# Causal attention on one core: three score banks, one output bank, and row maxima that travel in two halves

**Profile.** How to read it: one execution, slowest core, us unless ns; L and a number is a source line. 1 busy time by engine, 2 the same in 40 slices (tenths; PEclk the granted TensorE clock), 3 DMA queues, 4 the chain that set the end, 5 groups by cost and what they waited for, 6 DMA issues and landing times. The chain is left out here.

```text
span 4452.5 us, 60226 instructions
## 1 busy us (share of the span) xinstructions
PE 3362.7 (76%) x19964; PEld 2068.6 (46%) x19964; DVE 2433.4 (55%) x5376; ACT 1646.7 (37%) x3220; POOL 1171.0 (26%) x1367
## 2 busy tenths in 40 slices
PE   6899999699889999989889899952551787762352
PEld 3343443488634444368734444431451555542352
DVE  3666665222387766532277767738324666668421
ACT  0454556133245555633235555620111322220110
POOL 5324231122311111132311111100673111210474
PEclk8999999799989999989979999965675698985676
DMA  5323231100143323100042323230674000021477
GB/s 127 55 41 72 37 65 16 42 0 0 47 69 52 73 44 58 16 1 0 10 85 59 65 43 66 30 113 24 153 162 119 0 1 0 0 90 47 114 159 180
DMA packets 224217, 260.03 MB, mean 58 GB/s; under 512 B 28144, under 2 KB 180848, under 8 KB 223344
## 3 DMA queue, kind: packets, MB, share of 16 engines
q1 hardware_dynamic: 199408, 219.32, 21.9%
q0 software_dynamic: 24576, 37.77, 4.8%
HBM read 168.98 MB, written 86.84 MB: 57 GB/s over the span
## 5 line engine op out<-in xcount | busy, mean ns | idle before, releaser
L617 DVE TENSOR_REDUCE attn_m<-attn_ps_a 128x1 f32<-128x512 f32 (+3 forms) x1920 | 1113.5, 628 | 337.0 <-PE attn_ps_a L470 172.7
L551 ACT ACTIVATE attn_probs<-attn_ps_s 128x512 f32<-128x512 f32 (+2 forms) x1920 | 991.2, 556 | 604.5 <-PE attn_ps_s L404 591.6
L404 PE MATMUL attn_ps_s<-attn_qs,attn_ks 99*128 99x512 bf16 (+3 forms) x2304 | 694.4, 333 | 132.0 <-ACT attn_probs L551 121.0
L467 PE MATMUL attn_ps_a<-attn_ks,attn_qs 96*128 96x512 bf16 (+3 forms) x2304 | 737.3, 342 | 51.1 <-DMA attn_ks<-stacks 23.7
L365 POOL TENSOR_SCALAR_AFFINE_SELECT attn_probs<-attn_probs 128x512 f32<-128x512 f32 x384 | 248.6, 650 | 1459.7 <-ACT attn_probs L551 1451.5
L404 PEld LDWEIGHTS attn_ps_s<-attn_qs,attn_ks 99*128 99x128 bf16 x2304 | 198.1, 97 | 596.4 <-ACT attn_probs L551 442.2
L422 PE MATMUL attn_ps_o<-attn_probs,attn_v_aug 128*32 128x512 f32 (+3 forms) x4608 | 453.7, 513 | 13.3 <-POOL attn_probs L365 13.3
L467 PEld LDWEIGHTS attn_ps_a<-attn_ks,attn_qs 96*128 96x128 bf16 x2304 | 229.6, 100 | 198.7 <-DVE attn_m L617 81.5
L470 PE MATMUL attn_ps_a<-causal_q,ident_b 128*128 128x128 bf16 x1536 | 320.3, 227 | 0.0
L819 POOL TENSOR_TENSOR mlp_mid_lo<-mlp_whole,mlp_mid_hi 128x512 fp32r<-128x512 f32 x128 | 164.3, 1289 | 394.0 <-ACT mlp_mid_hi L836 394.0
L422 PEld LDWEIGHTS attn_ps_o<-attn_probs,attn_v_aug 128*32 128x32 f32 x4608 | 123.1, 112 | 245.6 <-issue 171.7
(11 more groups left out here) (276 smaller groups left out, 6323.3 us busy)
## 6 DMA issues: line engine op xcount, KB each, us to landing
stacks<-attn_cq SPq DMA_DIRECT2D x96, 384.0 KB, 2.4
attn_qs<-stacks SPq DMA_DIRECT2D x288, 128.0 KB, 4.2
attn_ks<-stacks SPq DMA_DIRECT2D x288, 128.0 KB, 6.7
moe1e_w_gu<-in_gate_up SPq DMA_DIRECT2D x64, 192.0 KB, 3.1
moe2e_w_gu<-in_gate_up SPq DMA_DIRECT2D x64, 192.0 KB, 3.2
moe_rows<-moe_rows SPq DMA_DIRECT2D x16, 640.0 KB, 3.9
moe_sums<-moe_zeros SPq DMA_DIRECT2D x2, 4224.0 KB, 16.0
moe_sums<-x_res SPq DMA_DIRECT2D x2, 4096.0 KB, 16.0
```

Of the source, the lines that this page charges most:

```text
L404: mm = nc.tensor.matmul(bank[:, w * i:w * i + w], ks[r][0:KALL, h, 128 * kt:128 * kt + 128], qs[r][0:KALL, h, q0:q0 + w], start=True, stop ...
L467: mm = nc.tensor.matmul(bank[:, w * i:w * i + w], qs[r][0:KSUM, h, 128 * qt:128 * qt + 128], ks[r][0:KSUM, h, k0:k0 + w], start=True, stop ...
L551: nc.scalar.activation(to, of, ACT.Exp, scale=DH ** -0.5).then_inc(p_ready, 1)
L617: nc.vector.tensor_reduce(to, of, AX.X, ALU.max, negate=False).then_inc(mine(u), 1)
```

**Starting point.**

| what | value |
| --- | --- |
| time, median of 3 runs (lowest to highest) | 4448.02 us (4445.38 to 4461.94) |
| profiled execution: own time, span | 4454.18 us, 4452.5 us |
| granted TensorE clock, mean over the span | 0.868 |
| busy over the span: PE, DVE, ACT, POOL | 76%, 55%, 37%, 26% |
| score matmuls (L404), from first to last of the three layers | 109.2 to 2924.7 us, with two MLP layers between |
| slice 1444 to 1555 us (second attention layer): PE, DVE, ACT, POOL busy | 101.17, 81.83, 62.72, 16.07 us; clock 1.00 |
| the same slice: DMA engines' busy share | 0.38 |

**Computes.**

```python
q = (x @ wq.T).reshape(bs, S, H, dk).transpose(0, 2, 1, 3)   # k and v alike
q = _rope(q, cos, sin); k = _rope(k, cos, sin)                # first layer only
attn = jnp.einsum('bhqd,bhkd->bhqk', q, k) * scale
attn = jnp.where(causal, attn, -jnp.inf)
probs = jax.nn.softmax(attn, axis=-1)
out = jnp.einsum('bhqk,bhkd->bhqd', probs, v)
out = out.transpose(0, 2, 1, 3).reshape(bs, S, d) @ wo.T
```

**Patch.** There are three score banks, and TensorE writes scores two steps ahead, across the border of groups too; the two output banks become one, which both halves of the queries share. `qs`, the maxima and their semaphores are split by halves of the queries: each half has its own `NM`, its own DMAs and its own wait ahead of the scores. `LEAD` falls from 10 to 4. At a layer's start only the maxima of the first half (12 units) come ahead of the scores; the 28 others are side units of the first seven steps, and the second group's maxima start at step 7. The read of the stacks is split into first half of q, k, second half of q; for a layer's first group k is read on ScalarE's queue. The split of the projections is not changed.

```diff
-LEAD = 10
+BANKS = 3
+LEAD = 4
+NMX0 = sum(qt < TS // 2 for qt, *_ in MX_UNITS)
+LATE = 7
...
+    if it == 0:
+        for i in range(NMX0, NMX):
+            steps[(i - NMX0) * LATE // (NMX - NMX0)].append(("MX", 0, i))
+        steps[LATE + 1].append(("NM", 0, 1))
     for ahead in (2, 1):
         if it + ahead < NGRP:
             for i in range(NMX):
                 at = i * NST // NMX - LEAD
+                if it + ahead == 1:
+                    at = LATE + i * (NST - LEAD - LATE) // NMX
                 if (ahead == 2) == (at < 0):
                     steps[at % NST].append(("MX", it + ahead, i))
+                    if i == NMX0 - 1:
+                        steps[at % NST + 2].append(("NM", it + ahead, 0))
     if it + 1 < NGRP:
-        steps[NST - LEAD + 1].append(("NM", it + 1, 0))
+        steps[NST - 2].append(("NM", it + 1, 1))
...
-           [u for i in range(4, 8) for u in proj(i)] + [("MX", 0, i) for i in range(NMX)] + [("NM", 0, 0)] + \
-           [("MX", 1, i) for i in range(NMX) if i * NST // NMX < LEAD]
+           [u for i in range(4, 8) for u in proj(i)] + [("MX", 0, i) for i in range(NMX0)] + [("NM", 0, 0)]
...
-        qs = [sb(f"qs{i}", [P, HG, S], BF16) for i in range(RING)]
+        qs = [sb(f"qs{i}", [P, 2, HG, S // 2], BF16) for i in range(RING)]
...
-        ps_s = [pb(f"ps_s{i}", [P, 512], F32) for i in range(2)]
-        ps_o = [pb(f"ps_o{i}", [P, 512], F32) for i in range(2)]
+        ps_s = [pb(f"ps_s{i}", [P, 512], F32) for i in range(BANKS)]
+        ps_o = pb("ps_o", [P, 512], F32)
...
+                read_q(sp, it, 0)
+                if it >= 1:
+                    read_k(sp, it)
+                read_q(sp, it, 1)
...
+            place_max(0, 0)
             read_stack(1)
-            place_max(0)
+            place_max(0, 1)
...
-                    place_max(it + 1)
+                    place_max(it + 1, 0)
+                    place_max(it + 1, 1)
...
-                if n == 0:
-                    wait_m_in(pe, it)
-                if total >= 2:
-                    pe.wait_ge(p_ready, START + total - 1)
+                if n in (0, NST0):
+                    wait_m_in(pe, it, c)
+                if total >= BANKS:
+                    pe.wait_ge(p_ready, START + total - BANKS + 1)
...
-                if kt == 0 and it >= 1:
-                    pe.wait_ge(o_copied, START + 2 * (it - 1) + c + 1)
+                if kt == 0 and (it >= 1 or c == 1):
+                    pe.wait_ge(o_copied, START + 2 * it + c)
...
-            scores(0, 0)
+            for n in range(BANKS - 1):
+                scores(0, n)
             for it in range(NGRP):
                 for n in range(NST):
-                    if n + 1 < NST:
-                        scores(it, n + 1)
+                    if NST * it + n + BANKS - 1 < NST * NGRP:
+                        scores(*divmod(NST * it + n + BANKS - 1, NST))
...
-                if it + 1 < NGRP:
-                    scores(it + 1, 0)
...
             for u in first:
+                if u == ("V", 0, 0):
+                    for i in range(2):
+                        act.wait_ge(cq_out[i], START + 32)
+                    read_k(nc.scalar, 0)
                 read(u)
```

More of the change, by code:

```diff
@@ L129 @@
 NST = len(ST_UNITS)
+NST0 = sum(c == 0 for c, *_ in ST_UNITS)
 QUADS = [(c, kt) for c in range(2) for kt in range(4 * c + 4)]
@@ L217, in attention_layer @@
         rest = sb("rest", [P, 2, 512], F32)
-        qs = [sb(f"qs{i}", [P, HG, S], BF16) for i in range(RING)]
+        qs = [sb(f"qs{i}", [P, 2, HG, S // 2], BF16) for i in range(RING)]
         ks = [sb(f"ks{i}", [P, HG, S], BF16) for i in range(RING)]
         v_aug = sb("v_aug", [P, 2, TS, 18 * DH], F32)
[L221 to L224, removed]
+        m0 = [sb(f"m0{i}", [P, 2, HG, TS // 2], F32) for i in range(2)]
+        m1 = [sb(f"m1{i}", [P, HG, TS // 2], F32) for i in range(2)]
+        mt = sb("mt", [HG * TS // 2, 2, 3, P], BF16)
+        m_rest = sb("m_rest", [HG * TS // 2, 2, P], F32)
         probs = sb("probs", [P, PROBS, HG, 512], F32)
@@ L238, in attention_layer @@
         cq_ready, cq_out = sem("cq_ready"), [sem(f"cq_out{i}") for i in range(2)]
-        stack_in, m_in = [sem(f"stack_in{i}") for i in range(RING)], [sem(f"m_in{i}") for i in range(RING)]
+        q_in, k_in = [[sem(f"q_in{c}{i}") for i in range(RING)] for c in range(2)], [sem(f"k_in{i}") for i in range(RING)]
+        m_in = [[sem(f"m_in{c}{i}") for i in range(RING)] for c in range(2)]
         nm_ready, mt_ready = sem("nm_ready"), sem("mt_ready")
@@ L264, in mine, with wait_m_in, wait_q_in, wait_k_in @@
             return side_read[place[u] % SIDE]
[L266 to L270, removed]
+        def wait_m_in(engine, it, c):
+            engine.wait_ge(m_in[c][it % RING], START + 48 * (it // RING + 1))
+        def wait_q_in(engine, it, c):
+            engine.wait_ge(q_in[c][it % RING], START + 96 * (it // RING + 1))
+        def wait_k_in(engine, it):
+            engine.wait_ge(k_in[it % RING], START + 96 * (it // RING + 1))
+        def part_of(it, what, part):
+            b, g = divmod(it, NG)
+            return stack_dram[b % 2, what, part, HG * DH * g:HG * DH * (g + 1), :].rearrange("(h d) t -> d h t", d=DH)
+        def read_q(queue, it, c):
+            for s, part in enumerate(Q_PARTS):
+                queue.dma_start(qs[it % RING][DH * s:DH * s + DH, c], part_of(it, 0, part)[:, :, 512 * c:512 * c + 512]).then_inc(q_in[c][it % RING], 16)
+        def read_k(queue, it):
+            for s, part in enumerate(K_PARTS):
+                queue.dma_start(ks[it % RING][DH * s:DH * s + DH], part_of(it, 1, part)).then_inc(k_in[it % RING], 16)
         @block.sync
@@ L279, in write_stack @@
                 if b >= 2:
-                    wait_stack_in(sp, NG * (b - 2) + NG - 1)
+                    for c in range(2):
+                        wait_q_in(sp, NG * (b - 2) + NG - 1, c)
+                    wait_k_in(sp, NG * (b - 2) + NG - 1)
                 to = stack_dram[b % 2, what, :, P * (i // 4):P * (i // 4) + P, 512 * half:512 * half + 512]
@@ L290, in read_stack, with place_max @@
                     sp.wait_ge(s_psum, START + NST * (it - RING + 1))
[L291 to L298, removed]
+                read_q(sp, it, 0)
+                if it >= 1:
+                    read_k(sp, it)
+                read_q(sp, it, 1)
+            def place_max(it, c):
+                sp.wait_ge(mt_ready, START + 2 * it + c + 1)
                 if it >= RING:
@@ L302, in place_max @@
                     row = KSUM + part
-                    sp.dma_start(qs[it % RING][row:row + 1, :, :].rearrange("o h t -> o (h t)"), mt[:, part, :]).then_inc(m_in[it % RING], 16)
+                    sp.dma_start(qs[it % RING][row:row + 1, c].rearrange("o h t -> o (h t)"), mt[:, c, part, :]).then_inc(m_in[c][it % RING], 16)
             sp.dma_start(w_qk[:], wqk_dram[0].rearrange("(k p) n -> p k n", p=P)).then_inc(w_in, 16)
@@ L397, in scores @@
                 total = NST * it + n
-                if n == 0:
-                    wait_m_in(pe, it)
-                if total >= 2:
-                    pe.wait_ge(p_ready, START + total - 1)
-                bank, r = ps_s[total % 2], it % RING
+                if n in (0, NST0):
+                    wait_m_in(pe, it, c)
+                if total >= BANKS:
+                    pe.wait_ge(p_ready, START + total - BANKS + 1)
+                bank, r = ps_s[total % BANKS], it % RING
                 for i, h in enumerate(heads):
-                    mm = nc.tensor.matmul(bank[:, w * i:w * i + w], ks[r][0:KALL, h, 128 * kt:128 * kt + 128], qs[r][0:KALL, h, q0:q0 + w],
+                    mm = nc.tensor.matmul(bank[:, w * i:w * i + w], ks[r][0:KALL, h, 128 * kt:128 * kt + 128], qs[r][0:KALL, c, h, q0 - 512 * c:q0 - 512 * c + w],
                                           start=True, stop=True)
@@ L421, in products @@
                     v0 = VW * (HG * (it % NG) + h)
-                    mm = nc.tensor.matmul(ps_o[c][32 * h:32 * h + 32, off:512], v_aug[:, it // NG % 2, kt, v0:v0 + 32], probs[:, at, h, off:512],
+                    mm = nc.tensor.matmul(ps_o[32 * h:32 * h + 32, off:512], v_aug[:, it // NG % 2, kt, v0:v0 + 32], probs[:, at, h, off:512],
                                           start=(kt == 0), stop=(kt == 4 * c + 3))
@@ L433, in unit @@
                 elif kind == "MX" and u[2] == 0:
-                    wait_stack_in(pe, u[1])
+                    wait_k_in(pe, u[1])
+                    wait_q_in(pe, u[1], 0)
+                elif kind == "MX" and u[2] == NMX0:
+                    wait_q_in(pe, u[1], 1)
+                elif kind == "NM" and u[2] == 0:
+                    wait_read(pe, [("MX", u[1], i) for i in range(NMX0)])
                 elif kind == "NM":
@@ L466, in unit @@
                     for i, h in enumerate(heads):
-                        mm = nc.tensor.matmul(bank[:, w * i:w * i + w], qs[r][0:KSUM, h, 128 * qt:128 * qt + 128], ks[r][0:KSUM, h, k0:k0 + w],
```

(30 more changed lines are left out.)

**Predicted.** The prediction took TensorE to set the pace, so that time could shrink only by its waits. The terms summed as 4448 - 90 - 12 + 30 = 4376 us, with a range of 4335 to 4432 us.

**After the run.** New time over old: 0.9972, so close to no change.

| what | before | after |
| --- | --- | --- |
| time, median (20 runs each, side by side) | 4452.47 us | 4440.19 us |
| ratio, 95% interval | | 0.9972 (0.9962 to 0.9982) |
| profiled execution: own time, span | 4454.18, 4452.5 us | 4445.94, 4444.2 us |
| granted TensorE clock, mean over the span | 0.868 | 0.861 |
| TensorE busy over the span | 3362.7 us | 3320.8 us |

The change saved 12 us, a sixth of the 72 that were forecast, and the time lies above the range. The layers' times are read off the timelines of TensorE and ScalarE: transposes of h, transposes of the attention's output for the last sequence, and ScalarE's copy of the first half of the first group's outputs. The starts grew by 15.9 us in all and the rest of the layers shrank by 26.0 us; the first layer as a whole takes 2.7 us more.

The account below looks back on a forecast made before the run.

Parts of the forecast that it names:

- the late maxima: In the first layer, the first half of the maxima may land late behind the parts' writes: 10 us added.
- The third bank: In steady attention, holds one more exponential, so three quarters of TensorE's 121.0 us wait for score banks goes: 90 us saved.
- The layer's start: At each layer's start, 4 us saved by fewer maxima ahead of the scores, with the second queue's gain: 12 us.
- 28 in seven steps: At a layer's start, the other 28 maxima units fall into seven steps, where VectorE's 628 ns each make 18 us.
- The 23.7 us of waiting for stacks: TensorE's wait for stacks, of which the second queue takes a part, counted within the 12 us saved.
- The shared output bank: Should cost nothing: its copy is issued four to six steps before the products that wait for it.
- The extra waiting for side banks: A faster TensorE waits more often for VectorE to free a side bank, 21.0 us before: 20 us added.
- about 2,020 us of the span in the three layers: The part of the span said to lie in the three attention layers, where TensorE sets the pace.

**Why the forecast was wrong.**

**The main cause.** The forecast was 4376 us and the kernel took 4440.19, because the halves of the row maxima brought two new waits into TensorE's order that the forecast left out or priced far too low. With the transposes moved one and two steps later and the first half sent ahead of the third of the four writes, these two waits fell from 111.9 to 29.8 us and the kernel (the mended kernel below) took 4366.69 us, ratio 0.9806 (0.9784 to 0.9828) where the change as made has 0.9972. So the two placements, with the dips of the clock that went with them, cost about 74 us. That the kernel then lies 9 us from the forecast is in part luck: its layers' starts take 13 us more than before, where 12 less were forecast, and the rest of the layers gains more than was counted.

**The step that failed first: nothing was charged for the transposes.** Splitting the maxima doubled the transposes, and each was put two to three steps behind the last of its maxima, with no block of products between. TensorE takes its matmuls in the program's order, and there VectorE, at 629 ns a unit, had not yet reduced them. Before, a group's one transpose stood two steps behind its last maxima too, but with 16 products between, and waited at most 0.8 us in steady groups. TensorE's waits for the transposes went from 15.4 to 66.0 us. With only the transposes moved, these fell to 7.2 us and the kernel to 4400.44 us (0.9890): layers two and three fell from 704 to 682 us each.

**The second: the late maxima were priced at 10 us.** The mechanism was named (the first half lands behind the parts' writes in the first layer), its size was not. Waits for the maxima in `qs` were 45.9 us, 23 of them in six groups of the first layer, where the queue stood at the four writes (for 29.72 us in the group that was looked at) and TensorE idled 3.35 to 4.42 us; the rest is in the layers' starts. Sending the first half earlier, alone, took the kernel to 4410.51 us (0.9915) and the first layer from 769.7 to 737.8 us.

**What no term held: the clock.** In 13 of the 30 groups behind the first of layers two and three TensorE ran at 1.2 GHz for some 3 to 7 us, in all but the last group of layer two near the waits for the transposes, none of them above 1.4 us. Groups with projections took up to 43.7 us with such a dip and 40.9 without it. With the transposes alone moved, no group behind the first of these layers dipped; in the mended kernel, three did. The waits alone do not decide it: all twelve groups with projections show nearly the same waits, and eight of them dipped. The Trainium skill, "TensorE: Matmul & The Clock Gate", section "A second HAM failure mode: psum-queue depth-cycling", tells of a kernel whose brief idle times between groups of matmuls let the clock swing between its two levels at a cost in throughput. The trace agrees, in that only waits of 0.26 to 1.4 us stand near these dips.

**The third bank: 90 us were counted for it, and alone it gave 35.** The forecast took 90 of the 121.0 us that TensorE waited for score banks. The bank without the halves took 4415.58 us (0.9925); on top of the halves as placed it was worth some 55 us (1.0095 with two banks, 0.9972 with three). The mended kernel was not run with two banks, so how the 83 us that the mended kernel gains on the one before divide between bank and halves stays open. The wait for score banks fell by 52.5 us in the change as made and by 33 (to 87.9) in the mended kernel. What fell besides is TensorE's busy time, from 3362.7 to 3298.9 us in the latter for the same matmuls (and 48 transposes more). About half of this is the clock: of 59 us that the groups behind a layer's first are busy less, 31 lie in groups that ran below full clock in one of the two kernels. For the 28 us in groups at full clock in both, likely the smaller gaps at the score banks had been counted as busy, since the ends of matmuls are modelled; the profile cannot show it directly. Nor is the gain spread evenly over the groups. In the change as made the last three groups of every layer took 35 us less in all, and the others behind the first 9 us more; in the mended kernel it is 40 and 61 us less. A layer's last group, which has almost no side work, fell from 30 to 31 us to 23 to 25, with its clock from 0.84 or 0.85 to 0.93 or 1.00, and so came near ScalarE's 40 exponentials of 561 ns. An ordinary group with projections in layer two went from 41.2 to 39.8 us at best.

**The halves themselves.** With two banks the halves took 4490.99 us (1.0095). So the halves as placed cost 40 us without the bank, and some 21 us with it (0.9972 beside 0.9925). But they are not a mistake in themselves: whole maxima, sent near the end of a group, made 36 borders wait 55.0 us once scores ran two steps ahead, and the mended kernel beats the bank alone by some 50 us.

**The layer's start: forecast 12 us less, measured 15.9 us more.** The forecast set 12 units ahead and 28 in seven steps at 18 us; those steps took 19.9 us in layer two. The 23.7 us of waiting for stacks did go, as it said. It left out that nothing now stands between the first transpose and its DMA (4.23 us of idle time there), that the second half's DMA holds the thirteenth score tile (2.81 us), and that ScalarE, issuing k's reads, keeps the copies of v and so TensorE (5.16 us; 20.3 in three layers). With k read on the common queue again, in the mended kernel, no difference could be told apart: 4357.87 beside 4366.69 us. The Trainium skill, "DMA: Bandwidth & Descriptors", section "Issuing engines are not separate DMA queues", says that starting transfers from several engines saves no more than the time to start them. The runs agree in that no gain of the second issuer could be told: in the profile the starts are 13 us shorter without it.

**What held.** The shared output bank added no wait of the products for its copy. The extra waiting for side banks was charged at 20 us and was 2 (21.0 to 22.7). The forecast put about 2,020 us of the span in the three layers where they take 2188.9, but no term hangs on that.

**What to carry to other kernels.**

Before splitting a transfer, walk each new instruction through the in-order engine and the in-order queue that it joins: whose result does it need there, and what already stands ahead of it? Here a consumer put right behind its producers on an engine without slack waited for the producer's lag, and moving it behind the next block of independent work took some 36 us off. The kernel before had its transpose as few steps behind, with such a block between, and waited little. When a change removes a wait and the time stays, look for new waits of the same total before concluding that the gain was never there.

**What the runs showed of the hardware.**

In the change as made the granted clock of TensorE fell from 2.4 to 1.2 GHz in 13 of 30 groups, where no wait was above 1.4 us: the spacing of matmuls of 512 columns went from 0.22 to 0.43 us, for some 3 to 7 us. Seven of the dips came with waits of 0.41, 0.8 and 1.4 us, four with 0.26, 0.45, 0.46 and 0.85 us, one after 0.69 and 0.79 us, and one in a last group after 0.61 us. Equal waits did not always bring a dip: four groups with 0.41, 0.8 and 1.4 us kept the full clock. In the kernel before, the clock also fell in a layer's last two groups, after waits of 0.2 to 0.6 us for score banks. The kernel with the transposes alone moved waits longer in total for score banks than the change as made (87.4 to 68.5 us), and its 30 groups have no dip. What brings a dip was not settled here.
